# A fused attention and feed-forward layer: another order of work in the attention-only stage, and the last token block's LayerNorm and residual on TensorE

## The edit

- Slots before `G0`: TensorE takes the sums (`sum_z`) ahead of the projections (`qkv`), and the context ahead of the statistics; ScalarE empties the qkv bank (`qkv_out`) right after `inv_z` and not at the end of the slot. Slots `EDGE + 1` and `EDGE + 2` have orders of their own.
- The variance has an entry of its own in `STAGES`: in ordinary chunks it stands one slot after the squared mean, and on VectorE ahead of the next `scores`.
- At the start the second chunk's x is loaded ahead of the q and v weights, and the three-part split of the bias is done and copied in two halves.
- Last window: VectorE only scales by the rstd in six of the eight blocks; TensorE adds residual, shift and scaled value by three matmuls with the identity into PSUM, and ScalarE copies the result to the staging buffer. Two blocks stay on VectorE. TensorE runs 24 matmuls, whose result nothing reads, ahead of this. The residual is read during the last window into the other `xn2` buffer; the store goes out in eight DMAs. `b4` is negated there (`scalar=-1.0`).

```diff
+ON_PE = 6
+LAST_ORDER = (0, 1, 2, 6, 3, 4, 5, 7)
+WARM = 24
...
-STAGES = {"sq1": 0, "ao": 1, "sq3": 1, "st1": 1, "st3": 2, "msqA": 2, "rstdA": 3, "norm3": 3, "norm1": 4,
-          "sq2": 4, "st2": 5, "msqB": 5, "rstdB": 6, "norm2": 6}
+STAGES = {"sq1": 0, "ao": 1, "sq3": 1, "st1": 1, "st3": 2, "msqA": 2, "varA": 3, "rstdA": 3, "norm3": 3, "norm1": 4,
+          "sq2": 4, "st2": 5, "msqB": 5, "varB": 6, "rstdB": 6, "norm2": 6}
... GpSimd queue
             p.dma_start(out=wqkv_sb.ap()[:, 0:16 * 128], in_=wqkv_d[:, 0:16 * 128]).then_inc(sem["wk_in"], 16)
+            load_x(1)
             p.dma_start(out=wqkv_sb.ap()[:, 16 * 128:32 * 128], in_=wqkv_d[:, 16 * 128:32 * 128]
...
-            load_x(1)
... SyncE queue
+            def last_residual():
+                for b in range(XR):
+                    s.wait_ge(sem[f"x2_out{b}"], 16 * len(range(b, NS, XR)))
+                s.wait_ge(sem["fin_done"], 8 * (NW - 1))
+                s.dma_start(out=x2l.rearrange("p (s c) -> p s c", s=SPW),
+                            in_=x2v[:, SPW * (NW - 1):, :]).then_inc(sem["x2l_in"], 16)
+
+            def last_store(b):
+                if b < ON_PE:
+                    s.wait_ge(sem["last_out"], 2 * b + 2)
+                else:
+                    s.wait_ge(sem["fin_done"], 8 * (NW - 1) + b - ON_PE + 1)
+                s.dma_start(out=yTv[:, 2 * b:2 * b + 2, (NW - 1) * W:],
+                            in_=last_stage(2 * b, 2).rearrange("p (f t) -> p f t", f=2)
+                            ).then_inc(sem[f"y_out{b // 2}"], 16)
...
-            s.wait_ge(sem["brow_done"], 1)
-            for part in range(3):
-                s.dma_start(out=brow_sb.ap()[8 * part:8 * part + 8, :],
-                            in_=gated[0:8, (4 + part) * 1024:(5 + part) * 1024]
-                            ).then_inc(sem["brow_in"], 16)
+            for h in range(2):
+                for part in range(3):
+                    s.wait_ge(sem["brow_done"], 3 * h + part + 1)
+                    s.dma_start(out=brow_sb.ap()[8 * part:8 * part + 8, 512 * h:512 * h + 512],
+                                in_=gated[0:8, (4 + part) * 1024 + 512 * h:(4 + part) * 1024 + 512 * h + 512]
+                                ).then_inc(sem["bk_in" if h == 0 else "brow_in"], 16)
...
+                if w == NW - 1 and m == 16:
+                    last_residual()
+                if g == TAIL + 2:
+                    for b in LAST_ORDER:
+                        last_store(b)
... TensorE
+            def last_sums():
+                t.wait_ge(sem["stat_free"], len(phase))
+                for i in range(WARM):
+                    t.matmul(out=sps.ap(), lhsT=ident_sb.ap(), rhs=wqkv_sb.ap()[:, 0:W],
+                             start=True, stop=True, skip_group_check=True)
+                t.wait_ge(sem["ao_done"], NS)
+                t.wait_ge(sem["qkv_out"], 8 * NS)
+                t.wait_ge(sem["x2l_in"], 16)
+                for f in range(2 * ON_PE):
+                    out = last_banks[f % 5]
+                    if f >= 5:
+                        t.wait_ge(sem["last_out"], f - 4)
+                    t.matmul(out=out.rearrange("p (s t) -> p s t", s=SPW), lhsT=ident_sb.ap(),
+                             rhs=x2lv[:, f, :, :], start=True, stop=False, skip_group_check=True)
+                    if f == 0:
+                        t.wait_ge(sem["b4_done"], NW)
+                    t.matmul(out=out, lhsT=ident_sb.ap(), rhs=b4_sb.ap(),
+                             start=False, stop=False, skip_group_check=True)
+                    t.wait_ge(sem["mul_done"], f // 2 + 1)
+                    t.matmul(out=out, lhsT=ident_sb.ap(),
+                             rhs=xn2_sb[(NW - 1) % 2].ap()[:, f * W:(f + 1) * W],
+                             start=False, stop=True, skip_group_check=True).then_inc(sem["last_mm"], 1)
...
+                if g == EDGE + 1:
+                    context(g - 2)
+                    stats_in(g, "st1", "A", 1)
+                    qkv(s + 1, k)
+                    stats_in(g, "st3", "A", 3)
+                    sum_z(g - 1)
+                    continue
+                if g == EDGE + 2:
+                    stats_in(g, "st2", "B", 2)
+                    context(g - 2)
+                    qkv(s + 1, k)
+                    sum_z(g - 1)
+                    continue
                 if g < G0:
+                    if 0 <= g - 1 < G1:
+                        sum_z(g - 1)
                     if 0 <= s + 1 < NS:
                         qkv(s + 1, k)
-                    if 0 <= g - 1 < G1:
-                        sum_z(g - 1)
+                    if 0 <= g - 2:
+                        context(g - 2)
                     stats_in(g, "st1", "A", 1)
-                    if g == EDGE + 1:
-                        context(g - 2)
                     stats_in(g, "st3", "A", 3)
                     stats_in(g, "st2", "B", 2)
-                    if 0 <= g - 2 and g != EDGE + 1:
-                        context(g - 2)
                     continue
... ScalarE
-                if g == EDGE + 2:
+                elif g == EDGE + 2:
                     squares(2, SPW - 1)
-                if 0 <= g - 1 < NG:
+                elif 0 <= g - 1 < NG:
                     inv_z(g - 1)
+                if g <= EDGE and 0 <= s + 1:
+                    qkv_out(s + 1, k)
...
+                if EDGE < g < EDGE + 3:
+                    inv_z(g - 1)
...
+                if w == NW and m == 2:
+                    for f in range(2 * ON_PE):
+                        a.wait_ge(sem["last_mm"], f + 1)
+                        a.activation(out=last_stage(f), in_=last_banks[f % 5], func=AF.Copy
+                                     ).then_inc(sem["last_out"], 1)
...
-                if 0 <= s + 1 < NS:
+                if g > EDGE and s + 1 < NS:
                     qkv_out(s + 1, k)
... VectorE
+            def last_finish():
+                v.wait_ge(sem["rstd4_done"], NW)
+                v.scalar_tensor_tensor(out=b4_sb.ap(), in0=mean4_sb.ap(), scalar=-1.0, in1=a4_sb.ap(),
+                                       op0=ALU.mult, op1=ALU.mult).then_inc(sem["b4_done"], 1)
+                for b in LAST_ORDER:
+                    if b < ON_PE:
+                        last_mul(b).then_inc(sem["mul_done"], 1)
+                        continue
...
+                c = g // STEPS - 1
+                if g != EDGE + 1 and not closes(c):
+                    variance_in(g)
                 if g == EDGE + 2:
-                    variance_in(g)
                     normalise_in(g)
                 if 0 <= g + 1 < NG:
                     scores(g + 1)
-                c = g // STEPS - 1
+                if g == EDGE + 1 or closes(c):
+                    variance_in(g)
                 if g == EDGE + 1:
-                    variance_in(g)
                     normalise_in(g)
-                elif closes(c):
-                    variance_in(g)
...
-                if not (EDGE < g < EDGE + 3 or closes(c)):
-                    variance_in(g)
...
-                if w >= 1:
+                if 1 <= w < NW:
                     for b in FINISH_IN.get(m, ()):
                         finish(w - 1, b)
+                elif w == NW and m == 2:
+                    last_finish()
```

More of the change, by code:

```diff
@@ L123, in stat_order @@
     return phase, part
-STAGES = {"sq1": 0, "ao": 1, "sq3": 1, "st1": 1, "st3": 2, "msqA": 2, "rstdA": 3, "norm3": 3, "norm1": 4,
-          "sq2": 4, "st2": 5, "msqB": 5, "rstdB": 6, "norm2": 6}
-BEFORE_FIRST = dict(STAGES, st3=1, msqA=1, rstdA=1, norm3=1, sq2=2, st2=2, msqB=2, rstdB=2, norm2=2)
-BEFORE_LATER = dict(STAGES, st3=1, msqA=2, rstdA=2, norm3=2, sq2=2, st2=3, msqB=3, rstdB=3, norm2=3)
+STAGES = {"sq1": 0, "ao": 1, "sq3": 1, "st1": 1, "st3": 2, "msqA": 2, "varA": 3, "rstdA": 3, "norm3": 3, "norm1": 4,
+          "sq2": 4, "st2": 5, "msqB": 5, "varB": 6, "rstdB": 6, "norm2": 6}
+BEFORE_FIRST = dict(STAGES, st3=1, msqA=1, varA=1, rstdA=1, norm3=1, sq2=2, st2=2, msqB=2, varB=2, rstdB=2, norm2=2)
+BEFORE_LATER = dict(STAGES, st3=1, msqA=2, varA=2, rstdA=2, norm3=2, sq2=2, st2=3, msqB=3, varB=3, rstdB=3, norm2=3)
 def closes(c):
@@ L147, in chunk_in @@
         return c if c + 3 < NS else None
-    if stage in ("msqA", "rstdA"):
+    if stage in ("msqA", "varA", "rstdA"):
         return c
@@ L275, in build_program, with last_stage @@
     sums = sps.ap()[:, 0:4 * TS].rearrange("p (l a t) -> p l a t", l=2, a=2)
+    x2l = xn2_sb[NW % 2].ap()
+    x2lv = x2l.rearrange("p (s f t) -> p f s t", s=SPW, f=NFT)
+    last_banks = [t.ap() for t in (fps[2], fps[3], cps[0], cps[1], qps)]
+    def last_stage(f, n=1):
+        return stage[:, f * W:(f + n) * W]
     def es4(g):
@@ L290, in build_program @@
     sem = {n: nc.alloc_semaphore(n) for n in (
-        "wk_in", "wq_in", "wv_in", "wout_in", "ind_in", "ident_in", "bias_in", "bo_in", "bcol_in", "brow_in", "x2r_in",
-        "ffn_mm", "z_mm", "ctx_mm", "qkv_mm", "stat_mm", "y2stat_mm",
```

(58 more changed lines are left out.)

## What the kernel has to compute

```python
def attn(x):                                   # per token: 32 "channels" of 64, attention among the channels
    xc = x.reshape(N, Ls, 32, 64)
    qkv = einsum('nlck,cki->nlci', xc, Wqkv) + bqkv
    q, k, v = split(qkv, 3, axis=-1)
    scores = einsum('nlcd,nled->nldce', q, k) / 64 ** 0.5
    a = softmax(scores, axis=-1)
    ctx = einsum('nldcm,nlcd->nldm', a, v).transpose(0, 1, 3, 2)
    return (einsum('nlck,ko->nlco', ctx, Wout) + bout).reshape(N, Ls, 2048)

def ffn(x):                                    # 2048 -> 8192 -> 2048
    return (silu(x @ w_gate.T) * (x @ w_up.T)) @ w_down.T

x = x + layernorm(attn(layernorm(x)))          # x: 4 x 4096 x 2048, float32
x = x + layernorm(ffn(layernorm(x)))
```

## Baseline

| | us |
|---|---|
| median of 3 runs | 3510.99 (3510.07 to 3511.64) |
| profiled execution, time | 3508.22 |
| its span (slowest core; all cores 3497.5 to 3506.7) | 3506.7 |
| TensorE busy | 3263.7 (93%) |
| VectorE busy | 2545.0 (73%) |
| ScalarE busy | 2111.3 (60%) |
| first FFN matmul at | 454.6 |
| last FFN matmuls end at | 3473.0 |

### Its profile

One profiled execution on the slowest core, in us unless ns is written; L12 is line 12 of the kernel. 1 busy time (PEld: TensorE's weight loads), 2 busy tenths in 40 slices (PEclk: granted clock), 3 DMA queues, 4 the chain that ended last, 5 costly groups with the idle time before them and its releaser, 6 DMA issues.

```text
span 3506.7 us, 57793 instructions; the slowest of 8 cores (3497.5 to 3506.7 us)
## 1 busy us (share of the span) xinstructions
PE 3263.7 (93%) x19475; PEld 1575.8 (45%) x19475; DVE 2545.0 (73%) x2894; ACT 2111.3 (60%) x3566; POOL 147.9 (4%) x286
## 2 busy tenths in 40 slices
PE   5777779999999999999999999999999999999996
PEld 4555534444444444444444444444444444444442
DVE  6888867999998899899998899899988542211002
ACT  6888856777766666677766676777766332222000
POOL 1111100000001100000000000000000000000000
PEclk9888899999999999999999999999999999999998
DMA  9999999999957789888844455444444466555554
GB/s 117 114 113 115 128 163 195 197 194 203 197 126 125 132 194 211 201 196 191 199 141 132 127 168 178 139 138 137 141 130 130 136 194 187 154 153 151 149 149 139
DMA packets 161474, 550.80 MB, mean 157 GB/s; under 512 B 17384, under 2 KB 17408, under 8 KB 161184
## 3 DMA queue, kind: packets, MB, share of 16 engines
q1 hardware_dynamic: 120672, 409.11, 39.5%
q0 software_dynamic: 40512, 138.00, 30.3%
HBM read 659.80 MB, written 125.83 MB: 224 GB/s over the span
## 4 chain that ended last, share of the span: by engine, by line
PE 62%; DVE 18%; issue 11%; ACT 5%; DMA 3%; DVEq 1%; ACTq 0%; POOL 0%; SPq 0%; POOLq 0%
PE fps L455 36%; PE fps L476 17%; DVE es_sb L871 5%; DVE es_sb L841 3%; DVE zs_sb L852 2%; PE cps L520 2%; PE sps L583 2%; DMA w_sb<-wc 2%; PE fps L536 2%; DVE zs_sb L849 2%; ACT es_sb L769 1%; DVE es_sb L875 1%; DVE m_sb L882 1%; PE qps L566 1%; ACT gated_sb L769 1%
## 5 line engine op out<-in xcount | busy, mean ns | idle before, releaser
L455 PE MATMUL fps<-xn_sb,w_sb 128*128 128x512 bf16 x8192 | 1817.7, 380 | 35.7 <-DMA w_sb<-wc 25.8
L455 PEld LDWEIGHTS fps<-xn_sb,w_sb 128*128 128x128 bf16 x8192 | 784.7, 98 | 1006.8 <-issue 99.0
L476 PE MATMUL fps<-gated_sb,w_sb 128*128 128x512 bf16 x4096 | 914.5, 380 | 0.0
L769 ACT ACTIVATE es_sb<-es_sb 128x4096 bf16<-128x4096 bf16 x239 | 868.0, 3632 | 24.9 <-DVE es_sb L841 24.6
L476 PEld LDWEIGHTS fps<-gated_sb,w_sb 128*128 128x128 bf16 x4096 | 390.1, 98 | 483.2 <-issue 32.5
L871 DVE TENSOR_TENSOR es_sb<-es_sb,u_sb 128x4096 bf16<-128x4096 bf16 x239 | 547.9, 2292 | 25.7 <-DVE u_sb L867 1.2
L841 DVE TENSOR_TENSOR es_sb<-q_sb,kd_sb 128x4096 bf16<-128x4096 bf16 x239 | 546.0, 2285 | 7.6 <-PE cps L520 7.6
L640 ACT ACTIVATE e_sb<-fps 128x512 f32<-128x512 f32 x256 | 152.2, 595 | 596.9 <-PE fps L455 596.8
L882 DVE TENSOR_TENSOR m_sb<-m_sb,fps 128x512 bf16<-128x512 bf16 x256 | 175.0, 683 | 342.0 <-ACT m_sb L654 341.6
L852 DVE TENSOR_TENSOR zs_sb<-zs_sb 128x1024 bf16<-128x1024 bf16 x570 | 267.9, 470 | 60.7 <-DVE zs_sb L849 0.9
L875 DVE TENSOR_TENSOR es_sb<-es_sb 128x2048 bf16<-128x2048 bf16 x189 | 231.5, 1225 | 20.3 <-DVE es_sb L871 0.9
(11 more groups left out here) (87 smaller groups left out, 1872.1 us busy)
## 6 DMA issues: line engine op xcount, KB each, us to landing
w_sb<-wc SPq DMA_DIRECT2D x716, 512.0 KB, 4.0
wc<-wgH POOLq DMA_DIRECT2D x64, 512.0 KB, 19.2
wc<-wuH POOLq DMA_DIRECT2D x64, 512.0 KB, 19.0
wc<-wdH POOLq DMA_DIRECT2D x64, 512.0 KB, 8.7
w_sb<-wdH POOLq DMA_DIRECT2D x52, 512.0 KB, 6.0
yT<-gated_sb SPq DMA_DIRECT2D x16, 1024.0 KB, 6.8
xs_sb<-xH POOLq DMA_DIRECT2D x32, 256.0 KB, 12.7
x2w<-xs_sb SPq DMA_DIRECT2D x32, 256.0 KB, 6.9
```

The lines of the kernel that those rows point to most:

```text
L455: mm = t.matmul(out=fps[(i + 2) % 4].ap(), lhsT=w_sb[n % RING].ap()[:, ft * 128:(ft + 1) * 128], rhs=xn2_sb[w % 2].ap()[:, ft * W:(ft + 1) ...
L476: mm = t.matmul(out=fps[2 + dt % 2].ap(), lhsT=w_sb[n % RING].ap()[:, sh * 128:(sh + 1) * 128], rhs=gated[:, h * W:(h + 1) * W], start=(h ...
L769: a.activation(out=es, in_=es, func=AF.Exp, scale=0.125).then_inc(sem["exp_done"], 1)
```

## Timing with the edit

The kernel needs nearly the same time, 0.27% less.

| | before | after |
|---|---|---|
| median of 10 runs each, us | 3512.01 | 3503.05 |
| ratio, 95% interval | | 0.9973 (0.9961 to 0.9985) |
| span of the profiled execution (slowest core) | 3506.7 | 3499.0 |
| first FFN matmul (median of the 8 cores) | 456.7 | 436.4 |
| start of the last FFN matmul to the end (median of the 8 cores) | 34.2 | 25.8 |

Four of the ten runs before and three of the ten after took over 380 us longer, with one or both dies at a lower granted clock, and the ratio leaves them out (medians without them 3511.5 and 3502.5 us).

The account below looks back on a forecast made before the run. The loop of the three engines, none full, was taken to set the attention-only stage's pace, with TensorE full between there and the tail. Terms: 28 - 6 + 5 + 12 = 39 us saved, so 3472 us, range 3452 to 3494.

Parts of the forecast that it names:

- Faster attention-only stage: Attention-only stage: variance one slot later ends VectorE's wait for the squared mean; about 4 us per chunk, 28 us over seven.
- Earlier start of the kernel: Kernel start: splitting the bias and loading x earlier shortens waits of TensorE (6.5 us) and ScalarE (12.6 us); may give 5 us.
- Loss at the start of the feed-forward: Start of the feed-forward: beginning earlier, it meets more casts still running while TensorE waits for weights; 6 us taken back.
- Tail: Last rstd to last store: VectorE's work shrinks from 23.4 to about 10.5 us, last store still some 4 us; 12 us saved.
- The strongest way to the other side: Attention-only stage and feed-forward: ScalarE waits for statistics, 5 us per chunk, plus weight stalls; 3520 us, chance of slower 0.04.

## Review

### Why the prediction was wrong

The direction was right; the size was not: 9 us of 39. The main cause: **once the compute engines are faster in the attention-only stage, the front of the kernel is limited by the DMA work, the casts of the weights to bf16 that GpSimd's queue issues. They finish no earlier than before (the last of the 89 unpaced ones was issued at 464.8 us before and at 472.6 after), so the 21 us won up to the start of the feed-forward are lost again within its first 18 weight groups of 16 matmuls, waiting for weights.** Point by point:

- **Faster attention-only stage (28 us forecast).** The forecast: the variance comes a slot later, VectorE no longer waits for the squared mean, and seven chunks gain 4 us each. The mechanism was right and its size too large. The wait, 32.1 us in six chunks, went, and an undisturbed chunk got 3.2 us faster. (A chunk took 51.0 us before and 47.9 after; the forecast's 48 us was the length of the window that had been read.) In return VectorE waited 23.1 us for the inverse sums where it had waited 6.3, and 10.3 us for the rstd; and one chunk waited 8 us for its x, which GpSimd loads at the same moment as before because it stands in order behind the casts. From slot 8 to slot 60 (six and a half chunks) the lead grew by 14 us, not 28. This term was too large by half, but more would not have helped: with that x loaded earlier the feed-forward began another 5 us earlier, and at weight group 18 nothing was left of it.
- **Earlier start of the kernel (5 us forecast).** The forecast: split bias rows and an earlier x end two waits. 5.4 us at slot 8, of which 4.1 are there at the first exp; the wait of TensorE for the bias rows (6.5 us) is gone, and ScalarE's for x fell from 12.6 to 5.3 us.
- **Loss at the start of the feed-forward (6 us forecast, 22 measured).** This is the step that failed. The forecast: more casts will still be running when the feed-forward starts, and that takes 6 us back. The feed-forward began 21 us earlier; 18 weight groups later it was 0.9 us late. TensorE waited 25.3 us for weight loads instead of 9.8 on one core, and the lower granted clock between these waits cost about 5 us more than before, by an estimate from the clock of 20 us windows (0.83 to 0.91, where it had been 0.91 to 1.00). The DMA share of 1.0 in the attention-only stage had been read as a side condition, with a loss in proportion to the wait of 15.0 us seen before. It was the bound: the casts keep their own pace, one in 5 to 6 us, whatever the compute engines do (the 61st was issued at 312.7 us before and at 313.2 after), and with the feed-forward earlier they and the paced casts that follow run beside its loads for about 70 us instead of 19. A load then takes 25.0 us to land instead of 17.4, and only five buffers cover it. The DMA view names both kinds of transfer, issued by different engines and both slower than before. By the Trainium skill, page "DMA: Bandwidth & Descriptors", section "Queues, rings and completion order", each of the 16 DMA engines takes turns between the queues that have work, a packet at a time. The trace agrees in so far as both the loads of SyncE and the casts of GpSimd took longer, 25.0 against 17.4 us and 26.4 against 22.0; the turns themselves were not looked at.
- **The experiments.** With the new front and the old tail the kernel took 3501.25 us against 3499.86 before on the same chip, ratio 1.0004 (0.9994 to 1.0015): the front is worth nothing by itself, though the feed-forward starts over 20 us earlier. With the whole change and six casts fewer ahead of the feed-forward (82 instead of 88, the rest paced a little closer, the traffic the same) the kernel took 3462.51 us, 37 us less than before and 39 less than the front alone; TensorE's wait for weights fell to 4.0 us and the lead stayed: group 18 started at 504.6 us instead of 534.6, and 28.8 us of that were left at group 480. In the kernel before, moving the same six casts started group 18 only 3.3 us earlier (528.2 against 531.5, on a chip with one slower die, where the time fell by 3.0 us, within its spread): there the backlog ended soon after the feed-forward had begun, so with the old order the compute engines were the bound, and the DMA work lay only just below.
- **Tail (12 us forecast).** The forecast: TensorE and ScalarE take over most of the last block's arithmetic, which shrinks to 10.5 us, and the last store still needs 4. 8.4 us measured, from the last feed-forward matmul to the end. The arithmetic was sized well: 10.5 us from the rstd to the last copy, 23.4 before. The last store was not: 4 us were assumed, as before, when each store of 1 MB had the DMA engines to itself and landed in 4.2 us. With the arithmetic twice as fast, all of the 4.2 MB of output want to leave within 8 us, the engines are full from the first store on, and after the last copy it takes another 8.1 us (3490.9 to 3499.0) where it was 4.5. The kernel before with the new tail alone took 3599.82 us against 3609.9 on the chip with one slower die (on its other die 3503.4 against 3508.4, within the spread); in its trace the tail was 26.9 us long, 34.2 with the old one on the same chip.
- **The strongest way to the other side** was named as ScalarE waiting for the statistics, since the context now comes ahead of them (5 us per chunk), plus weight stalls, 3520 us. Its first half did not come: ScalarE waited 9.5 us in 300 us for the statistics, 4.4 before. Its second half did, and it took all of the front's gain.
- The remaining 2 us, from group 24 (+1.7) to the last gate/up group (+3.7), are not explained; the cores of one execution differ by more.

The sum as measured, at the median of the cores: 21 us ahead at the start of the feed-forward, 22.7 us lost to group 24, 2 lost later, 8.4 won in the tail, so 5 us (the starts are of the six cores with complete records, the tail of all eight; the median span of the eight fell by 6.9 us); the slowest core, which the time follows, gained 7.7 us in the profiled executions and 9 at the median of the runs. What was not tried is how far the number of early casts can go down before the feed-forward's own pace suffers.

### What to carry to other kernels

Where the DMA share of a stage is 1.0, ask what its background transfers still have to do when the next stage begins, before counting what a faster compute chain saves; an issuing queue that waits for the landing of its own older transfers and never for a compute engine is the sign in the trace, and shifting those transfers is the cure. The sign was there with the old order too, where the same shift gained 3 us at the 18th weight group and not 30: it pays once the compute chain is faster than the transfers. The same holds for a tail: when the arithmetic before the stores is halved, the stores become the bound, and the time of a store that had the engines to itself no longer holds.

### What the runs showed of the hardware beyond that

Two streams of transfers from two issuing queues slow each other far more than a median over the kernel tells: the 512 KB weight load takes 4.0 us at the median of the kernel, and from 440 to 540 us 14.1 beside paced casts, 17.4 beside a backlog that ends in this stretch, 25.0 beside one that fills most of it. Moving six of 192 casts behind the start of their consumer started weight group 18 3.3 us earlier with the old front and 30 us earlier with the new one.

Waits of TensorE of a few us each were enough to lower its granted clock. With 25.3 us of waits for weights between 435 and 560 us the clock of core 2 was 0.91, 0.83, 0.91 and 0.91 in the windows of 20 us from 460 to 540; with six casts fewer and 4.0 us of such waits it was 1.00 in all four.
